# A four-layer graph network: column spreads and a layer norm's variance move from VectorE to ScalarE, and the seam between batch elements is reordered

## The edit

The spreads of the scores and of the maximum, of the reciprocal sums and of the inverse norms become ScalarE instructions. The attention layer's residual addition gives the row sums through its accumulator; ScalarE squares the shifted tile with an accumulator, which gives variance plus epsilon, and the statistics, their aggregation and the addition of epsilon on VectorE are left out for that layer. On TensorE the softmax sums and the row sums go ahead of the last aggregation step and of the last gram product. On ScalarE the scaling of the mixed gaussian goes behind two projection splits. On VectorE two gram squares go behind the residual addition, and the remainders of the score splits behind the maximum. The weight loads share two semaphores in place of eight.

```diff
+ROOT = 1.0 / math.sqrt(U)
+DELTA = math.sqrt(EPS_LN / U)
...
             def k_rows(s, j):
 
                 pe.wait_ge(kmat_ready[s], j + 1)
+                pe.wait_ge(ytl_ready[s], j * 4 + 2)
...
                 gram(s, js, l, 0, 1)
-                aggregate(r, jn, (2, 3))
+                aggregate(r, jn, (2,))
                 softmax_sums(r, jn)
+                aggregate(r, jn, (3,))
+                sum_rows(r, jn)
                 gram(s, js, l, 1, 1)
-                sum_rows(r, jn)
                 values_head(s, l, 0)
...
+            def spread_kq(s, j):
+                act.wait_ge(kq_ready[s], j + 1)
+                run(M[s][:, 3, 0:P], qmax_col[s][:].to_broadcast([P, P]))
+                run(squares(M[s][:, 2, :]), qk[s][:, :, 1:2].to_broadcast([P, FT, P])).then_inc(kmat_ready[s], 1)
+
+            def spread_sums(s, j):
+                act.wait_ge(rsum_ready[s], j + 1)
+                run(squares(M[s][:, 3, :]), rsum[s][:].unsqueeze(2).to_broadcast([P, FT, P])).then_inc(smat_ready[s], 1)
+
+            def spread_l(s, j, l):
+                act.wait_ge(rn_ready[s], j * 2 + (l + 1))
+                run(squares(M[s][:, 2, :])[:, 0:NT, :],
+                    rnq[s][:, 0, :].unsqueeze(2).to_broadcast([P, NT, P])).then_inc(mat_ready[s], 1)
...
+            def variances(s, j):
+
+                for o in range(NT):
+                    act.wait_ge(mean_ready[s], j * 2 + (o + 1))
+                    last = run(M[s][:, 1 + o, :], X[s][:, o, :], ACT.Square, scale=ROOT, bias=nmean[s][:, o:o + 1],
+                               accum_out=veps[s][:, o:o + 1])
+                last.then_inc(var_ready[s], 1)
...
                     gauss(r, jr, 1)
-                    mix_gauss(r, jr, 1)
                 split_z(s, js, l, 0, 0)
                 split_z(s, js, l, 0, 1)
+                if jr is not None:
+                    mix_gauss(r, jr, 1)
                 split_adj_x(r, jn)
+                spread_kq(r, jn)
...
                 shift_x(r, jn)
+                spread_sums(r, jn)
                 copy_agg(r, jn)
                 copy_gram(s, js, l, 1)
+                variances(r, jn)
                 shift_gram(s, js, l)
                 split_v(s, js, l, 0)
+                spread_l(s, js, l)
                 normalise(r, jn, 0)
...
-                lo(0)
-                lo(1)
                 dve.wait_ge(yth_ready[s], j * 4 + 4)
                 own(s, j, nc.vector.tensor_copy(qk[s][:], psum[s][:, :, nodes:nodes + 2]))
-                own(s, j, nc.vector.reduce_max(qmax_col[s][:], qk[s][:, :, 0], AX.X))
-                nc.vector.tensor_copy(squares(M[s][:, 2, :]), qk[s][:, :, 1:2].to_broadcast([P, FT, P]))
-                nc.vector.tensor_copy(M[s][:, 3, 0:P],
-                                      qmax_col[s][:].to_broadcast([P, P])).then_inc(kmat_ready[s], 1)
-                lo(2)
-                lo(3)
+                nc.vector.reduce_max(qmax_col[s][:], qk[s][:, :, 0], AX.X).then_inc(kq_ready[s], 1)
+                for n in range(FT):
+                    lo(n)
...
                     ins = stt(X[s][:, o, :], M[s][:, 1 + o, :], minus_bm[:, o:o + 1], X[s][:, o, :],
-                              ALU.max, ALU.add)
+                              ALU.max, ALU.add, accum_out=xsum[s][:, o:o + 1])
                     ins.then_inc(res_ready[s], 1)
+                    dve.wait_ge(res_ready[s], j * 6 + (o + 1))
+                    ts(nmean[s][:, o:o + 1], xsum[s][:, o:o + 1], -ROOT / U, DELTA,
+                       ALU.mult, ALU.add).then_inc(mean_ready[s], 1)
+
+            def first_shift(s, j):
+
+                dve.wait_ge(rstd_ready[s], j * 3 + 1)
+                stt(shift[s][:], xsum[s][:], -1.0 / U, rstd[s][:], ALU.mult,
+                    ALU.mult).then_inc(shift_ready[s], 1)
...
                 sum_squares(r, jn)
                 scale_agg(r, jn)
+                add_x(r, jn)
                 square(s, js, l, 1, 1)
                 squares_g(s, js, l)
-                add_x(r, jn)
-                norm_stats(r, jn, 0)
-                norm_var(r, jn, 0)
                 square(s, js, l, 1, 0)
                 squares_l(s, js, l)
-                norm_shift(r, jn, 0)
-                normalise(r, jn, 0)
+                first_shift(r, jn)
+                first_normalise(r, jn)
                 split_v(s, js, l, 0)
-                spread_l(s, js, l)
                 cosine_start(s, js, l)
```

More of the change, by code:

```diff
@@ L23 @@
+import math
 from contextlib import ExitStack
@@ L100, in gnn_stack @@
         mv = [sbuf(f"mv{s}", [P, NT, 2]) for s in range(2)]
+        xsum = [sbuf(f"xsum{s}", [P, NT]) for s in range(2)]
+        nmean = [sbuf(f"nmean{s}", [P, NT]) for s in range(2)]
         shift = [sbuf(f"shift{s}", [P, NT]) for s in range(2)]
@@ L157, in gnn_stack @@
         ytl_ready = sems("ytl_ready")
+        kq_ready = sems("kq_ready")
         kmat_ready = sems("kmat_ready")
+        rsum_ready = sems("rsum_ready")
         kb_done = sems("kb_done")
@@ L176, in gnn_stack @@
         res_ready = sems("res_ready")
+        mean_ready = sems("mean_ready")
         var_ready = sems("var_ready")
@@ L221, in gnn_stack @@
         small_loaded = sem("small_loaded")
-        w_loaded = [sem(f"w_loaded{n}") for n in range(8)]
+        home_loaded = [sem(f"home_loaded{h}") for h in "ab"]
         zeros_ready = sem("zeros_ready")
@@ L249, in gnn_stack, with loaded @@
         load_of_job = {1: 2, 5: 6}
+        def loaded(n):
+            return home_loaded[n % 2], 16 * (n // 2 + 1)
         parts = [("l", 0), ("g", 1), ("v", 3), ("l", 4), ("g", 5), ("v", 7)]
@@ L287, in _ @@
                 src, dst, _, _ = loads[n]
-                sp.dma_start(dst, src.rearrange("(t p) d -> p t d", p=P)).then_inc(w_loaded[n], 16)
+                sp.dma_start(dst, src.rearrange("(t p) d -> p t d", p=P)).then_inc(home_loaded[n % 2], 16)
                 if n == 0:
@@ L360, in prepare @@
                 if kind == "o":
-                    pe.wait_ge(w_loaded[load_of_job[q]], 16)
+                    pe.wait_ge(*loaded(load_of_job[q]))
                 else:
@@ L708, in split_weight @@
                 kind, n = parts[i]
-                act.wait_ge(w_loaded[n], 16)
+                act.wait_ge(*loaded(n))
                 if part_free[i]:
@@ L887, in start @@
                 split_adj_x(0, 0)
+                spread_kq(0, 0)
                 prepare(1)
@@ L905, in start @@
                 shift_x(0, 0)
+                spread_sums(0, 0)
                 prepare(6)
@@ L908, in start @@
                 mirror(6)
+                variances(0, 0)
                 normalise(0, 0, 0)
@@ L971, in last_slot @@
                 shift_gram(s, j, 1)
+                spread_l(s, j, 1)
                 last_normalise(r, j)
@@ L1199, in sum_squares @@
                 own(s, j, nc.vector.reduce_sum(att_total[s][:], squares(psum[s][:, 2, :]), AX.X))
-                own(s, j, nc.vector.reciprocal(rsum[s][:], att_total[s][:]))
-                nc.vector.tensor_copy(squares(M[s][:, 3, :]),
-                                      rsum[s][:].unsqueeze(2).to_broadcast([P, FT, P])).then_inc(smat_ready[s], 1)
+                nc.vector.reciprocal(rsum[s][:], att_total[s][:]).then_inc(rsum_ready[s], 1)
             def scale_agg(s, j):
@@ L1215, in add_x, with first_normalise @@
                     ins = stt(X[s][:, o, :], M[s][:, 1 + o, :], minus_bm[:, o:o + 1], X[s][:, o, :],
-                              ALU.max, ALU.add)
+                              ALU.max, ALU.add, accum_out=xsum[s][:, o:o + 1])
                     ins.then_inc(res_ready[s], 1)
+                    dve.wait_ge(res_ready[s], j * 6 + (o + 1))
[5 more added lines that the diff above has]
+                    ALU.mult).then_inc(shift_ready[s], 1)
+            def first_normalise(s, j):
+                dve.wait_ge(shift_ready[s], j * 2 + 1)
+                ts(X[s][:, 0, :], X[s][:, 0, :], rstd[s][:, 0:1], shift[s][:, 0:1], ALU.mult,
+                   ALU.add).then_inc(cur0_ready[s], 1)
             def split_xt(s, j, l):
@@ L1252, in squares_g @@
                 ts(gbias[s][:], diag[s][:, 1, :], -0.5, inv_s2[l][:], ALU.mult, ALU.mult)
[L1254 to L1258, removed]
             def cosine_start(s, j, l):
@@ L1342, in start @@
                 add_x(0, 0)
[L1343 to L1346, removed]
+                first_shift(0, 0)
+                first_normalise(0, 0)
                 prepare(7)
@@ L1448, in last_slot @@
                 last_norm_shift(r, j)
-                spread_l(s, j, 1)
                 cosine_start(s, j, 1)
@@ L1486, in inverse_std, with first_inverse_std @@
                 nc.gpsimd.tensor_tensor(rstd[s][:], veps[s][:], minus_half[:], ALU.pow).then_inc(rstd_ready[s], 1)
+            def first_inverse_std(s, j):
+                pool.wait_ge(var_ready[s], j * 3 + 1)
+                nc.gpsimd.tensor_tensor(rstd[s][:], veps[s][:], minus_half[:], ALU.pow).then_inc(rstd_ready[s], 1)
             def last_inverse_std(s, j):
```

(4 more changed lines are left out.)

## The computation

```python
x = _layernorm(x + _L0_gnn_ref(x, wq, wk, adj, bm))            # attention
x = _layernorm(x + _L1_gnn_ref(x, adj, W_lang, W_grav, W_V, W_O, gate, log_sigma))
x = _layernorm(x + _L2_gnn_ref(x, adj, adj, bias))
x = _layernorm(x + _L3_gnn_ref(x, adj, W_lang, W_grav, W_V, W_O, gate, log_sigma))

# attention layer
q = einsum('c,bcn->bn', wq, x);  k = einsum('c,bcn->bn', wk, x)
scores = q[:, None, :] + k[:, :, None]
scores = where(scores > 0, scores, 0.01 * scores)
att = softmax(scores, axis=-1)
out = relu(einsum('oc,bcm->bom', adj, einsum('bcn,bmn->bcm', x, att)) + bm[None, :, None])
# kernel layers
A_l = max(zn @ zn.T, 0) * not_eye                               # cosine
A_g = exp(-max(sq + sq.T - 2 * z_g @ z_g.T, 0) / (2 sigma**2)) * not_eye
out = ((w_l * rownorm(A_l * adj) + (1 - w_l) * rownorm(A_g * adj)) @ v) @ W_O.T
```

## Baseline

| what | before |
|---|---|
| time, median of 3 runs | 2006.37 us (2006.11 to 2007.3) |
| profiled execution, its own time | 2007.79 us |
| its span | 2005.9 us |
| TensorE (PE) busy | 1927.9 us, 96% |
| VectorE (DVE) busy | 1638.9 us, 82% |
| ScalarE (ACT) busy | 1176.0 us, 59% |
| chain that ended last | PE 73%, DVE 17%, ACT 6% |
| one batch norm statistics pass, 128x512 | 690 ns |

### Profiler output for the unedited kernel

The page is one execution under the profiler, slowest core; times in us unless marked ns, Lnnn a source line. Parts: engine busy times, 40 slices in busy tenths (PEclk is TensorE's granted clock), DMA queues, the critical chain, the costliest instruction groups (busy, mean ns, idle before and its releaser), DMA issues.

```text
span 2005.9 us, 30639 instructions
## 1 busy us (share of the span) xinstructions
PE 1927.9 (96%) x11260; PEld 1665.0 (83%) x11260; DVE 1638.9 (82%) x4367; ACT 1176.0 (59%) x2236; POOL 133.6 (7%) x199
## 2 busy tenths in 40 slices
PE   7999999999999999999999999999999999999998
PEld 6888888888878888888888888888888888888887
DVE  5677878888888888878888888888878888888886
ACT  5555656566565656656565665655656565665654
POOL 0000010100001000000100001000000100001000
PEclk9999999999999999999999999999999999999999
DMA  4100010000001000010000001000010000001000
GB/s 147 53 11 11 1 43 1 11 33 12 32 1 43 1 11 32 1 43 1 16 27 11 33 1 43 1 12 32 1 43 1 29 15 11 33 1 43 1 11 32
DMA packets 23654, 44.44 MB, mean 22 GB/s; under 512 B 2640, under 2 KB 2896, under 8 KB 23504
## 3 DMA queue, kind: packets, MB, share of 16 engines
q1 hardware_dynamic: 23504, 42.48, 6.2%
HBM read 25.70 MB, written 16.78 MB: 21 GB/s over the span
## 4 chain that ended last, share of the span: by engine, by line
PE 73%; DVE 17%; ACT 6%; issue 2%; POOL 1%; DMA 0%; SPq 0%; POOLq 0%; DVEq 0%; ACTq 0%
PE psum L504 15%; PE psum L472 13%; PE psum L347 8%; PE psum L339 8%; PE psum L429 6%; PE psum L541 4%; PE psum L343 4%; ACT zs L704 3%; PE psum L535 3%; PE psum L534 3%; PE psum L433 3%; DVE full L1215 2%; DVE full L1208 2%; DVE stats L1091 2%; PE psum L583 2%
## 5 line engine op out<-in xcount | busy, mean ns | idle before, releaser
L504 PE MATMUL psum<-zs,xs 128*128 128x512 f32 x1024 | 277.1, 392 | 0.4 <-DVE zs L1014 0.4
L1014 DVE TENSOR_TENSOR zs<-psum,zs 128x512 fp32r<-128x512 f32 (+1 forms) x456 | 257.0, 609 | 23.6 <-ACT zs L704 23.5
L704 ACT ACTIVATE zs<-psum 128x512 fp32r<-128x512 f32 (+1 forms) x456 | 220.0, 538 | 70.8 <-PE psum L347 66.8
L347 PE MATMUL psum<-ident,full 128*128 128x128 f32 x1348 | 200.6, 277 | 60.6 <-DVE full L1109 26.2
L347 PEld LDWEIGHTS psum<-ident,full 128*128 128x128 f32 x1348 | 153.5, 140 | 117.0 <-DVE full L1109 39.5
L504 PEld LDWEIGHTS psum<-zs,xs 128*128 128x128 f32 x1024 | 189.8, 188 | 38.2 <-DVE zs L1014 0.6
L704 ACT ACTIVATE full<-psum 128x512 f32<-128x512 f32 x192 | 110.5, 592 | 80.8 <-PE psum L504 58.0
L504 PE MATMUL psum<-zs,vs 128*128 128x512 f32 x512 | 157.8, 389 | 0.0
L1486 POOL TENSOR_TENSOR rstd<-veps,minus_half 128x2 f32<-128x2 f32 x96 | 66.3, 690 | 1351.1 <-DVE veps L1099 1351.1
L339 PE MATMUL psum<-vs,zs 128*128 128x512 f32 x512 | 140.0, 395 | 0.7 <-ACT zs L704 0.7
L704 ACT ACTIVATE full<-full,last_shift,last_rstd 128x512 f32<-128x512 f32 x63 | 48.0, 808 | 153.8 <-DVE last_shift L1126 148.1
(11 more groups left out here) (190 smaller groups left out, 4731.3 us busy)
## 6 DMA issues: line engine op xcount, KB each, us to landing
full<-in_x_dram SPq DMA_DIRECT2D x32, 512.0 KB, 4.6
out_dram<-full SPq DMA_DIRECT2D x31, 512.0 KB, 3.0
full<-in_L_gnn_W_lang_dram SPq DMA_DIRECT2D x2, 1024.0 KB, 5.3
full<-in_L_gnn_W_grav_dram SPq DMA_DIRECT2D x2, 1024.0 KB, 6.9
full<-in_L_gnn_W_O_dram SPq DMA_DIRECT2D x2, 1024.0 KB, 6.0
full<-in_L_gnn_W_V_dram SPq DMA_DIRECT2D x2, 1024.0 KB, 5.2
out_dram<-full SPq DMA_DIRECT2D x2, 256.0 KB, 2.0
full<-in_adj_dram SPq DMA_DIRECT2D x1, 256.0 KB, 2.6
```

Source lines behind the costliest of these rows:

```text
L347: return mm(dst, src, ident[:], is_transpose=True, start=True, stop=True)
L504: last = mm(bank, x[s][:, e, cols], both_kinds(s, lo, e), start=(x is HTH and lo == 0 and e == 0), stop=(x is XL2 and e == FT - 1))
L704: return nc.scalar.activation(dst, src, func, **kw)
L1014: return tt(dst, src, plain(hi), ALU.subtract)
```

## Forecast, written ahead of the run

TensorE, busy 96% of the span, was taken to set the pace, with at most 52.4 us recoverable. About 0.4 us from each of two waits, 0.8 us times 31 seams, made 25 us: 1982 us, range 1962 to 1999 us.

## Measured

New time over old: 0.9874, so faster.

The changed kernel took 1981.9 us (median of 4 runs, 1981.57 to 1982.59), the kernel before 2006.84 us beside it (2006.11 to 2008.39): a ratio of 0.9874, 95% interval 0.9862 to 0.9887. The profiled execution has a span of 1980.2 us.

The account below looks back on a forecast made before the run.

Parts of the forecast that it names:

- the two halves of the sum: The gains expected at TensorE's two seam waits: about 0.4 us at the first and net about 0.4 us at the second.
- TensorE's two waits in the seam: Idle at the transposes of the spread score columns and of the normalised tile, 26.2 us each over 31 seams.
- The bound: At most 52.4 us, about 1.7 us a seam, could be returned by reordering TensorE's seam.
- First wait: At the spread score transposes: projection splits fill ScalarE's idle time, giving about 0.4 of 0.85 us back.
- The term for the spreads: At the score transposes: spreads moved from VectorE to ScalarE take some 0.4 us longer.
- Second wait: the row sums start 1.36 us earlier: At the normalised tile's transposes: softmax sums before the last aggregation step let the row sums start 1.36 us earlier.
- Second wait: the statistics leave VectorE, 1.27 us: In the chain to the normalised tile's transposes: two statistics passes, 1.27 us, leave VectorE; ScalarE's squares partly overlap the additions.
- New waits: TensorE waits some 0.5 us in symmetrising behind a later gram shift, and 0.2 us for the row sums.
- its net: About 0.4 us a seam expected back at the normalised tile's transposes after the added waiting.
- The way to the other side: ScalarE's spreads and squares delay the gram shift; symmetrising waits over 2 us a seam, about 2018 us; slower: chance 0.09.

## Looking back

### Why the prediction was right, and where its reasons were not

The prediction was 1982 us, in a range of 1962 to 1999 us; the time was 1981.9 us. The main cause is the new order of the seam, which took two waits of 26.2 us from TensorE and left 27.2 us of smaller ones. The order alone, put into the kernel before with all work left on its engines, took 1966.45 us beside 2006.34 us. The work that moved to ScalarE added nothing in the place where it stands: with it the kernel is 15.5 us slower than with the order alone. That the number came out almost to the microsecond is partly luck: the two halves of the sum each missed, and the misses cancelled (2 and 5).

1. **Only TensorE's two waits in the seam count (predicted at most 52.4 us, 25 us back).** Right in kind. Listed waits fell by 25.2 us, the time by 24.9 us. VectorE's busy time fell by 85.6 us in the changed kernel and only by 5.2 us in the kernel with the order alone, which is the faster one. The bound was wrong: with four more edits to the seam the kernel came 53.5 us under the one before, and a wait of 0.24 us a seam was still listed. A wait costs more than its listed time, and there was a third stop that the list does not show.

2. **First wait: 0.4 us of 0.85 us back, since two projection splits fill ScalarE's idle time.** Right in cause, too small in size. The listed wait went from 0.87 to 0.41 us, but up to the end of the transposes behind it a seam is 0.64 us shorter (9.71 to 9.07 us). The difference is the unlisted stop inside those transposes, at the last score remainder. With the scaling of the mixed gaussian put back ahead of the splits the wait rose by 0.70 us a seam and the kernel took 2003.79 us. The term for the spreads, 0.4 us lost by their move to ScalarE, had no row behind it. They take 0.83 us there (653.05 to 653.88) and took 0.57 us on VectorE (660.52 to 661.09), 0.26 us more. The move was not borne out as a cost: with these two spreads back on VectorE, and two score remainders ahead of them, the kernel took 1985.24 us, 3.3 us more.

3. **Second wait: the row sums start 1.36 us earlier.** Right in direction, too large, even less the 0.2 us of waiting foreseen at the row sums. Counted from the end of the score transposes, the softmax sums start 1.19 us earlier (14.15 to 12.96 us) and the row sums 0.93 us (16.20 to 15.27 us). With TensorE's order put back alone the kernel took 2015.1 us, since symmetrising then waited 1.55 us a seam.

4. **Second wait: the statistics leave VectorE, 1.27 us.** This step failed as a reason. With the statistics back on VectorE behind the gram squares the kernel took 1983.57 us; with the spread of the inverse norms moved behind the normalisation as well, 1968.79 us. What the second wait needs is the order: with the statistics on VectorE and the gram squares ahead of the additions, the additions waited 0.74 us for a gram copy and the kernel took 2009.31 us. In that order their place did matter: with the variance on ScalarE, and the gram squares and the gram shift first, the kernel took 1999.85 us, 9.5 us less.

5. **New waits: 0.5 us in symmetrising and 0.2 us at the row sums, net 0.4 us.** The places were right. The listed sizes are 0.19 and 0.29 us, 0.48 us together, which would leave 0.37 us of the 0.85 us. But from start to start the second half of the seam gave back only 0.19 us (25.05 to 24.86 us). The prediction's own terms, 0.85 less 0.7, give 0.15 us and not the 0.4 us that it wrote: its terms were nearer than its net, and the 0.2 us too many here made up for the 0.2 us too few of the first wait. The cause in symmetrising was right: ScalarE's gram shift stands behind two square passes, and with the statistics on VectorE that wait is gone. With the gram squares between the additions and the gram shift between the passes, the score spreads shared by two engines, a third of the gram product ahead of the row sums and the inverse norms' spread last, the waits in symmetrising and at the row sums are gone and the kernel took 1952.8 us.

6. **The way to the other side: symmetrising waits over 2 us, about 2018 us.** It did not come in the change, but the mechanism is real: it is what made 2015.1 us of the kernel with TensorE's order put back.

So the number was hit with one reason too many. The 15.5 us between the order alone and the changed kernel lie mostly in symmetrising. A seam takes 33.93 us with the change and 33.44 us with the order alone, and 0.39 us of these 0.49 us are there: its second four transposes start 0.79 us behind the first four where four take 0.40 us. In the remaining 0.1 us two places nearly cancel: from the softmax sums to the row sums TensorE takes 0.19 us more with the spread of the sums on ScalarE, and the transposes of the scores take 0.18 us less; the stretch ahead of these takes 0.08 us more. It is the square passes ahead of the gram shift that cost, and not the spreads: with all spreads on ScalarE, the inverse norms' spread last and the statistics on VectorE, the kernel took 1968.79 us, 2.3 us over the order alone. Nor is moved work a loss in itself: the kernel of 1952.8 us has nearly all of it (the spread of the maximum is back on VectorE), and the same kernel with the statistics back on VectorE, behind the gram squares, took 1958.38 us.

### What to carry to other kernels

Where one engine is busy 96% of the time, list its few repeated waits and ask of each which queue, in which order, releases it; changing that order gave 40 us here with no work moved, and moving work gave part of it back until its place in the queue was right. Check a gain from start to start and not by the listed waits alone: 0.46 us less of listed wait was 0.64 us of the seam in one place, and 0.37 us was 0.19 us in another. Work that goes to an idler engine joins an in-order queue there: what stands behind it there (here a gram shift, and a normalisation behind a spread that waits for GpSimd) is the price, whatever the idle share. Fill a wait only after looking at the next one on the same chain: filled alone, the wait at the row sums moved to symmetrising and the time stayed at 1981.9 us.

### What the runs showed of the hardware

A short wait of TensorE cost about 0.2 us more than its listed idle time in these traces. In the kernel with the statistics on VectorE behind the gram squares, with a listed 0.21 us between two groups of four transposes, the second started 0.81 us behind the first, and 0.40 us without; taking that wait away shortened the seam from 33.97 to 33.51 us and the kernel by 14.8 us, where 31 times 0.21 is 6.5 us. The rows show why: four transposes are recorded as 0.60 us, but the next group starts 0.40 us after they began when nothing holds it, so the end of one group lies under the start of the next, and a wait loses that overlap before it shows as idle time. (The profile models the ends of matmuls.) Behind a product of 128x512 it is the same: a matmul is recorded as 0.39 us where the next starts 0.23 us later, and the wait of 0.85 us at the normalised tile of the kernel before made the stretch from symmetrising to it 1.02 us longer than in the changed kernel, where no wait is listed there (2.96 us, 682.52 to 685.48, and 1.94 us, 675.99 to 677.93). The Trainium skill, "TensorE: Matmul & The Clock Gate", section "Step-by-step: what each phase is for", says of matmuls that the drain of one overlaps the fill of the next, while a single isolated one cannot hide its drain. These rows agree, for transposes of 128x128: 0.60 us recorded, 0.40 us to the next start.

A 128x512 square pass with accumulator took ScalarE 0.72 us and 0.18 us more for reading the accumulator, and two of them in a row from 673.04 to 674.72, 1.68 us. VectorE's two statistics passes with aggregation and epsilon took from 682.24 to 684.00 in the kernel before, 1.76 us. The move shortened the work itself by less than 0.1 us; what it gained is overlap, since the first pass runs beside the second addition: from the end of the additions to the variance it was 1.69 us before (682.31 to 684.00) and 1.04 us after (673.68 to 674.72).
